# Attention 0 takes its key-side fills by head half, with four take-outs; clearing in pieces, router weights by themselves

## The edit

The k fills of attention 0 come in the order: heads 0-7 (quads 0 and 1) of query half 0, heads 0-7 of query half 1, then heads 8-15 of both. The q fills keep their order. Bank 6 is taken out four times, 256 columns each, and a token half is finished after two of these. The three clearings of GpSimd (`mx`, `attn`, `v_st`) become six pieces placed in the list, the first behind the first normalised tokens. The router weights get a load, a tile and a cut of their own. A sigmoid on ScalarE stands at the start. Fillers are fewer, and the slots of nearly all steps are other ones, in all stages.

```diff
+K_ITEMS = [ITEMS.index((h, 2 * pr + odd)) for pr in range(2) for h in range(2) for odd in range(2)]
-    for blocks in (((0, 1),) if h == 0 else ((0, 1), (2, 3))):
+for i in K_ITEMS:
+    for blocks in (((0, 1),) if ITEMS[i][0] == 0 else ((0, 1), (2, 3))):
         K_FILLS += [(i, hp, blocks) for hp in range(2)]
...
     "start": (
-        ("ln", 0, 0, 4, 10, 4, 2, 13, 7),
+        ("ln", 0, 0, 2, 2, 3, 3, 4, 5),
...
     "attn0": (
...
-        ("end0", 1, 0, 39, 33, 46, 42, 48, 47),
-        ("ln", 2, 0, 47, 52, 50, 54, 52, 50),
-        ("route", 2, 0, 57, 57, 58, 58, 57, 58, 58, 57, 58),
+        ("end0", 1, 0, 35, 30, 40, 41, 42, 43),
+        ("ln", 2, 0, 43, 42, 43, 46, 45, 44),
+        ("route", 2, 0, 46, 46, 48, 46, 42, 50, 57, 50, 50),
...
-FILL_ORDER = "qqqqkkqkqkqqkqkqqkqkqqkkqkqqkqqqkkkqkqkqqkkkkkkk"
+FILL_ORDER = "qqqqqqkkqkqkqqqqqkqkqqqkkqkkqqkkqkkkqqqkkkkkkkkk"
...
-PV0_AT = (11, 11, 19, 24, 26, 34, 36, 39, 42, 47, 49, 49)
-TAKE0_AT = (24, 38, 51)
+PV0_AT = (14, 14, 24, 29, 32, 35, 40, 40, 45, 47, 53, 53)
+TAKE0_AT = (14, 35, 41, 58)
...
-TAKE_AFTER = (3, 7, 11)
+TAKE_AFTER = (1, 5, 7, 11)
...
-        WARM = {("turn", 0, 1): 12, ("turn", 2, 0): 10, ("wT", 0, 0): 10, ("wT", 2, 0): 12, ("logits", 2, 0): 4, ("proj", 1, 1): 24,
+        WARM = {("turn", 2, 0): 6, ("wT", 2, 0): 6, ("proj", 1, 1): 24,
                 ("max_turn", 0): 12, ("max_turn", 1): 8, ("down", 2, 0, 1): 12, ("down", 2, 0, 2): 12, ("down", 2, 1, 1): 12, ("proj", 4, 1): 10}
...
-            if quad % 2 == 0 and blocks[0] == 0 and (i == 0 or h == 1):
+            if quad % 2 == 0 and blocks[0] == 0:
                 wait_bank(eng, 6)
-            at0 = HALF * (quad // 2)
+            at0 = HALF * h
...
+            pr, h = divmod(turn, 2)
             if turn == 0:
                 eng.wait_ge(mx_zeroed, 2)
-                parts = [mem0.attn[:, pr, 0:n, 0:2 * HD] for pr in range(2)]
-                dve_take(eng, mem0, turn, 0, S, True, parts)
-            else:
-                dve_take(eng, mem0, turn, HALF * (turn - 1), HALF, True, [mem0.attn[:, turn - 1, n:2 * n, 0:2 * HD]])
+            dve_take(eng, mem0, turn, HALF * h, HALF, True, [mem0.attn[:, pr, n * h:n * (h + 1), 0:2 * HD]])
...
-                eng.wait_ge(attn_ready, 3 + vt.c)
+                eng.wait_ge(attn_ready, 2 * vt.c + 2)
...
+        def pool_zero(eng, piece):
+
+            if piece == 0:
+                eng.wait_ge(xnT_lo_ready, 1)
+                eng.memset(mem0.mx[:, :, :].bitcast(F32), 0.0).then_inc(mx_zeroed, 1)
+            elif piece == 1:
+                eng.memset(mem0.attn[:, :, :, :], 0.0).then_inc(mx_zeroed, 1)
+            else:
+                nt = piece - 2
+                eng.memset(v_st[:, nt, :, :, :], 0.0).then_inc(v_zeroed, 1)
...
+            eng.dma_start(wr[:, :], w0[:, WR * P:WR * P + E0]).then_inc(wr_in, 16)
             sp_load(eng, 0)
...
+            eng.activation(ve0[:, :], mhalf[:, :], ACT.Sigmoid)
             eng.wait_ge(consts_in, 16)
             eng.activation(ident_r[:, :], stage[:, 3, C_ID:C_ID + P], ACT.Copy).then_inc(const_ready, 1)
+            eng.wait_ge(wr_in, 16)
+            eng.activation(wr_hi[:, :], wr[:, :], ACT.Copy).then_inc(wr_hi_ready, 1)
```

More of the change, by code:

```diff
@@ L212 @@
     "start": (
-        ("ln", 0, 0, 4, 10, 4, 2, 13, 7),
-        ("cut", 0, "dve", 5, 6, 4),
-        ("cut", 1, "dve", 0, 8, 6),
+        ("ln", 0, 0, 2, 2, 3, 3, 4, 5),
+        ("cut", 0, "dve", 9, 3, 0),
+        ("cut", 1, "dve", 2, 7, 12),
     ),
     "ffn0 0 0": (
[L218 to L223, removed]
@@ L224 @@
-        ("cut", 7, "pool", 11, 11, 12),
-        ("cut", 8, "pool", 6, 2, 9),
-        ("raw", 1, "sp", 0),
[L227 to L232, removed]
+        ("route", 0, 0, 0, 0, 0, 0, 0, 0, 0, 0, 0),
+        ("cut", 2, "pool", 0, 0, 0),
+        ("cut", 3, "dve", 0, 1, 1),
+        ("cut", 4, "pool", 1, 1, 1),
@@ L233 @@
+        ("cut", 5, "dve", 6, 8, 10),
+        ("cut", 6, "pool", 10, 10, 12),
+        ("cut", 7, "pool", 12, 10, 19),
+        ("cut", 8, "pool", 9, 4, 12),
+        ("raw", 1, "sp", 0),
+        ("raw", 2, "sp", 4),
+        ("raw", 3, "sp", 7),
+        ("raw", 4, "sp", 6),
+        ("ln", 0, 1, 0, 0, 1, 3, 1, 6),
+        ("route", 0, 1, 10, 11, 11, 14, 4, 14, 15, 7, 10),
+        ("spread", 0, 0, 1, 5),
     ),
     "ffn0 0 1": (
-        ("tail0", 0, 0, 0, 0, 0, 0, 1, 0),
-        ("ln", 1, 0, 1, 1, 3, 5, 5, 5),
@@ L237 @@
[L237 to L241, removed]
+        ("tail0", 0, 0, 0, 1, 1, 1, 2, 1),
+        ("ln", 1, 0, 2, 2, 3, 5, 5, 7),
+        ("qkv", 1, 0, 2, 10, 10, 9, 11, 12, 12, 16, 12, 14, 15, 13, 14, 14, 16, 16, 16, 18, 19, 20, 22, 28, 19),
+        ("cut", 9, "pool", 6, 5, 4),
@@ L242 @@
+        ("cut", 10, "pool", 10, 17, 4),
+        ("cut", 11, "dve", 13, 16, 19),
+        ("spread", 0, 1, 11, 23),
     ),
     "ffn0 2 0": (
[L244 to L247, removed]
+        ("end0", 1, 1, 0, 4, 6, 6, 8, 8),
+        ("ln", 2, 1, 8, 7, 9, 12, 12, 11),
+        ("route", 2, 1, 13, 14, 14, 18, 25, 38, 32, 38, 38),
+        ("load", 12, "sp", 6),
@@ L248 @@
         ("load", 13, "sp", 6),
[L249 to L259, removed]
+        ("load", 14, "sp", 3),
+        ("load", 15, "sp", 7),
@@ L260 @@
+        ("cut", 12, "dve", 8, 8, 7),
+        ("cut", 13, "dve", 9, 8, 7),
+        ("cut", 14, "pool", 8, 3, 8),
+        ("cut", 15, "pool", 11, 9, 8),
+        ("cut", 16, "pool", 11, 10, 9),
+        ("cut", 17, "pool", 12, 10, 15),
+        ("cut", 18, "dve", 15, 14, 23),
+        ("cut", 19, "pool", 14, 13, 15),
+        ("spread", 2, 0, 6, 13),
     ),
     "ffn0 2 1": (
-        ("tail0", 2, 0, 1, 1, 1, 2, 4, 1),
-        ("ln", 3, 0, 1, 6, 5, 7, 7, 7),
-        ("route", 3, 0, 9, 9, 9, 11, 11, 12, 14, 15, 18),
@@ L265 @@
[L265 to L274, removed]
+        ("tail0", 2, 0, 0, 1, 1, 1, 1, 0),
+        ("ln", 3, 0, 2, 3, 3, 5, 7, 7),
+        ("route", 3, 0, 9, 9, 9, 12, 12, 22, 20, 22, 30),
@@ L275 @@
+        ("cut", 20, "pool", 0, 0, 0),
+        ("cut", 21, "pool", 0, 0, 0),
+        ("cut", 22, "pool", 4, 3, 0),
+        ("cut", 23, "pool", 2, 1, 7),
+        ("cut", 24, "pool", 8, 3, 14),
+        ("cut", 25, "pool", 9, 4, 10),
+        ("cut", 26, "pool", 9, 7, 19),
+        ("cut", 27, "dve", 25, 36, 27),
+        ("cut", 28, "pool", 18, 26, 22),
+        ("spread", 2, 1, 6, 7),
     ),
     "ffn1 3 0": (
-        ("tail0", 2, 1, 1, 1, 1, 1, 3, 1),
-        ("ln", 3, 1, 8, 10, 12, 14, 13, 13),
@@ L279 @@
[L279 to L282, removed]
+        ("tail0", 2, 1, 0, 0, 0, 0, 1, 1),
+        ("ln", 3, 1, 1, 0, 6, 8, 8, 9),
+        ("route", 3, 1, 14, 14, 16, 18, 19, 26, 30, 42, 45),
+        ("cut", 29, "pool", 15, 17, 35),
+        ("cut", 30, "pool", 1, 23, 25),
+        ("cut", 31, "pool", 11, 10, 20),
     ),
     "ffn1 3 1": (
-        ("tail1", 3, 0, 2, 2, 2, 2, 3, 2, 2, 3, 2, 6, 6),
@@ L286 @@
-        ("ln", 4, 0, 7, 7, 7, 11, 11, 10),
-        ("qkv", 4, 0, 11, 13, 17, 18, 20, 20, 20, 21, 20, 20, 21, 24, 26, 26, 30, 30, 31, 37, 32, 36, 39, 34, 36),
+        ("tail1", 3, 0, 2, 2, 2, 2, 2, 1, 2, 3, 6, 7, 8),
+        ("ln", 4, 0, 8, 12, 12, 14, 14, 13),
+        ("qkv", 4, 0, 13, 16, 15, 15, 20, 20, 20, 21, 22, 22, 21, 22, 27, 27, 30, 30, 31, 38, 31, 38, 40, 32, 41),
     ),
     "ffn1 5 0": (
-        ("end1", 4, 1, 2, 3, 4, 4, 4, 6, 9, 12),
-        ("ln", 5, 1, 12, 13, 14, 17, 17, 16),
@@ L292 @@
-        ("route", 5, 1, 20, 20, 19, 22, 22, 28, 27, 13, 20),
+        ("end1", 4, 1, 0, 3, 3, 5, 5, 3, 7, 12),
+        ("ln", 5, 1, 13, 13, 14, 17, 16, 16),
+        ("route", 5, 1, 18, 19, 23, 25, 27, 31, 31, 16, 25),
     ),
     "ffn1 5 1": (
-        ("tail1", 5, 0, 0, 0, 1, 4, 4, 4, 4, 6, 5, 10, 24),
+        ("tail1", 5, 0, 1, 2, 3, 4, 4, 1, 2, 4, 5, 10, 18),
         ("store", 5, 0, 11),
@@ L299 @@
         ("tail0", 0, 1, 1, 1, 1, 0, 2, 1),
-        ("ln", 1, 1, 1, 3, 3, 4, 1, 4),
-        ("qkv", 1, 1, 0, 5, 5, 5, 6, 5, 6, 5, 8, 6, 6, 9, 8, 8, 9, 9, 9, 12, 9, 10, 12, 13, 13),
-        ("end0", 1, 0, 39, 33, 46, 42, 48, 47),
-        ("ln", 2, 0, 47, 52, 50, 54, 52, 50),
-        ("route", 2, 0, 57, 57, 58, 58, 57, 58, 58, 57, 58),
-        ("bias", 1, 0, 4),
-        ("bias", 1, 1, 4),
+        ("ln", 1, 1, 1, 3, 2, 7, 5, 5),
+        ("qkv", 1, 1, 3, 7, 7, 6, 8, 7, 7, 9, 11, 7, 9, 11, 10, 11, 12, 10, 12, 14, 13, 18, 17, 15, 15),
@@ L307 @@
+        ("end0", 1, 0, 35, 30, 40, 41, 42, 43),
+        ("ln", 2, 0, 43, 42, 43, 46, 45, 44),
+        ("route", 2, 0, 46, 46, 48, 46, 42, 50, 57, 50, 50),
+        ("bias", 1, 0, 6),
+        ("bias", 1, 1, 7),
     ),
     "attn1": (
[L309 to L314, removed]
@@ L315 @@
-        ("ln", 5, 0, 28, 31, 29, 32, 31, 31),
-        ("route", 5, 0, 33, 35, 33, 36, 35, 37, 43, 31, 31),
+        ("tail1", 3, 1, 0, 0, 0, 0, 0, 0, 0, 1, 0, 2, 1),
+        ("ln", 4, 1, 4, 2, 4, 5, 4, 4),
+        ("qkv", 4, 1, 3, 6, 5, 6, 6, 5, 7, 7, 7, 7, 8, 8, 9, 8, 8, 9, 8, 11, 11, 14, 10, 7, 8),
+        ("bias", 4, 0, 0),
```

(91 more changed lines are left out.)

## The computation

```python
x = x + 0.5 * L0_ffn(layernorm(x))   # 32 experts of 64, 8 chosen, and a shared one
x = x + L0_attn(layernorm(x))        # causal softmax attention
x = x + 0.5 * L0_ffn(layernorm(x))
x = x + 0.5 * L1_ffn(layernorm(x))   # 8 experts of 512, 2 chosen
x = x + L1_attn(layernorm(x))        # relu attention, its own layernorm
x = x + 0.5 * L1_ffn(layernorm(x))
```

```python
def to_heads(t):
    return t.reshape(b, s, H, HD).transpose(0, 2, 1, 3)    # H = 16, HD = 8
scores = jnp.einsum('bhqd,bhkd->bhqk', Q, K) * scale       # causal
weights = softmax(where(mask, -1000000.0, scores))
attn = jnp.einsum('bhqk,bhkd->bhqd', weights, V)
attn = attn.reshape(b, s, D_OUT)                           # heads are not transposed back
return attn @ Wo + bo
```

```python
aff = sigmoid(x @ Wr + br); top_v, top_i = top_k(aff, 8); w = top_v / sum(top_v)
out = shared(x) + sum_e w_e * ((silu(x @ Wg_e + bg_e) * (x @ Wu_e + bu_e)) @ Wd_e + bd_e)
```

## Where the time went without the edit

| what | value |
|---|---|
| median of 3 runs | 370.55 us (369.98 to 372.5) |
| time of the profiled execution | 370.04 us |
| its span, slowest core (core 4) | 368.3 us |
| spans of the 8 cores | 362.7 to 368.3 us |
| TensorE busy | 320.7 us, 87% |
| VectorE busy | 249.2 us, 68% |
| ScalarE busy | 223.9 us, 61% |
| GpSimd busy | 96.5 us, 26% |
| chain that ended last | TensorE 62%, VectorE 14%, issue 8%, ScalarE 6%, DMA 5% |
| attention 0 | from about 73 to 135 us |

### Profiler output for the unedited kernel

How to read it: one execution, slowest core, us unless ns; L and a number is a source line. 1 busy time by engine, 2 the same in 40 slices (tenths; PEclk the granted TensorE clock), 3 DMA queues, 4 the chain that set the end, 5 groups by cost and what they waited for, 6 DMA issues and landing times.

```text
span 368.3 us, 7842 instructions; the slowest of 8 cores (362.7 to 368.3 us)
## 1 busy us (share of the span) xinstructions
PE 320.7 (87%) x2518; PEld 274.5 (75%) x2518; DVE 249.2 (68%) x687; ACT 223.9 (61%) x467; POOL 96.5 (26%) x119
## 2 busy tenths in 40 slices
PE   0878899978898888878788999999999998999995
PEld 0767789767666557777677899999867666989994
DVE  4464787763887733546677777978764746888884
ACT  3454555534543364127646689889879564877993
POOL 5122030021111130016432145542330030334243
PEclk9999999976999998989899999999999998999998
DMA  6487364000000010677483530130000000301200
GB/s 151 128 182 183 95 127 114 2 2 0 0 2 2 29 18 5 155 178 175 112 200 91 145 105 2 60 58 2 3 1 2 2 2 3 114 4 50 66 17 14
DMA packets 21448, 23.90 MB, mean 65 GB/s; under 512 B 3714, under 2 KB 17442, under 8 KB 21410
## 3 DMA queue, kind: packets, MB, share of 16 engines
q1 hardware_dynamic: 21410, 23.41, 26.0%
HBM read 22.46 MB, written 0.95 MB: 64 GB/s over the span
## 4 chain that ended last, share of the span: by engine, by line
PE 62%; DVE 14%; issue 8%; ACT 6%; DMA 5%; POOL 3%; SPq 1%; POOLq 0%; DVEq 0%; ACTq 0%
PE pair L581 9%; PE pair L583 8%; PE pair L582 8%; PE pair L696 7%; PE bank L877 4%; PE bank L581 3%; DMA wb<-weights 3%; PE pair L861 3%; PE bank L653 3%; PE bank L583 3%; PE bank L582 2%; PE pair L794 2%; DVE rmax L1241 2%; PE bank L846 2%; PE pair L825 2%
## 5 line engine op out<-in xcount | busy, mean ns | idle before, releaser
L581 PE MATMUL pair<-xnT_hi,w_hi 128*128 128x256 f32 x216 | 71.9, 333 | 3.1 <-DVE prod L1176 2.3
L582 PE MATMUL pair<-xnT_lo,w_hi 128*128 128x256 f32 x216 | 61.6, 285 | 0.0
L583 PE MATMUL pair<-xnT_hi,w_lo 128*128 128x256 f32 x216 | 61.6, 285 | 0.0
L1158 DVE TENSOR_TENSOR h_lo<-hid,h_hi 128x256 fp32r<-128x256 f32 x112 | 53.6, 510 | 8.5 <-ACT h_hi L979 8.3
L975 ACT ACTIVATE hid<-pair,bias 128x256 f32<-128x256 f32 x104 | 48.2, 474 | 7.7 <-PE pair L583 6.9
L971 ACT ACTIVATE gate<-pair,bias 128x256 f32<-128x256 f32 x64 | 29.3, 472 | 32.1 <-PE pair L583 29.1
L581 PEld LDWEIGHTS pair<-xnT_hi,w_hi 128*128 128x128 f32 x216 | 42.0, 194 | 5.3 <-DVE prod L1176 2.7
L696 PE MATMUL pair<-hid,w_down 128*128 128x256 f32 x128 | 39.1, 398 | 7.2 <-DVE hid L1152 7.2
L582 PEld LDWEIGHTS pair<-xnT_lo,w_hi 128*128 128x128 f32 x216 | 41.8, 194 | 1.1
L583 PEld LDWEIGHTS pair<-xnT_hi,w_lo 128*128 128x128 f32 x216 | 41.8, 193 | 0.0
L979 ACT ACTIVATE h_hi<-hid 128x256 fp32r<-128x256 f32 x96 | 39.2, 413 | 0.0
(11 more groups left out here) (181 smaller groups left out, 752.0 us busy)
## 6 DMA issues: line engine op xcount, KB each, us to landing
wb<-weights SPq DMA_DIRECT2D x32, 256.0 KB, 5.2
stage<-in_w SPq DMA_DIRECT2D x24, 256.0 KB, 5.1
wb<-weights SPq DMA_DIRECT2D x8, 512.0 KB, 5.8
w_down<-in_w SPq DMA_DIRECT2D x4, 256.0 KB, 8.3
stage<-in_wa SPq DMA_DIRECT2D x4, 256.0 KB, 5.1
heads<-aT SPq DMA_DIRECT2D x2, 256.0 KB, 3.7
x<-in_x SPq DMA_DIRECT2D x2, 128.0 KB, 3.8
row<-in_rows SPq DMA_DIRECT2D x1, 256.0 KB, 6.0
```

The costliest lines, as they stand in the source:

```text
L581: eng.matmul(o, w_hi_, v_hi, start=start, stop=False, **kw)
L582: eng.matmul(o, w_hi_, v_lo, start=False, stop=False, **kw)
L583: return eng.matmul(o, w_lo_, v_hi, start=False, stop=stop, **kw)
L1158: return eng.tensor_tensor(h_lo[:, m, :], hidden(vt, k), h_hi[:, m, :].bitcast(F32), ALU.subtract)
```

## Expected

The prediction took the kernel as bound by TensorE, busy 87% of the span, except where a serial chain starves it. Its sum was 370.5 - 1.5 - 5 - 3 + 2 = 363 us, range 358 to 369.

## Measured

New time over old: 0.9875, so faster.

The changed kernel takes 366.14 us (median of 4 runs, 366.03 to 366.79) against 370.57 us before (4 runs, 369.98 to 372.5): a ratio of 0.9875, 95% interval 0.9838 to 0.9913, or 4.4 us less. The forecast was 363 us. The profiled execution's slowest core (core 5) has a span of 364.1 us against 368.3.

A forecast was written before the change was run, and what follows sets the result against it.

The forecast's parts named there:

- the boundary gap closes (minus 5): Attention 0 to next expert stage: chain started two value products sooner hides behind the remaining fills; minus 5 us.
- the attention pays 2 us for it: Attention 0: query fills drawn forward on VectorE, nine key fills last, two more waits for the output bank; plus 2 us.
- the wait for the broadcast weights mostly goes (minus 3): Expert stage after attention 0: the 2.56 us wait for broadcast weights and what follows it mostly go; minus 3 us.
- an earlier router at the start gives 1.5 us: Start: clearing moved behind normalisation, router about 2.5 us sooner, part perhaps eaten by late broadcast weights; minus 1.5 us.
- The case for slower: Attention 0: query maxima starve keys, bank read four times, fewer fillers drop TensorE's clock; about 375 us; over 1% slower: 0.08.

## Afterwards

### Why the kernel gained 4.4 us, and what the forecast had right and wrong

**The main cause** is the order of the key fills and take-outs in attention 0. (A key fill makes scores that are exponentiated, a value product multiplies them with the values, and a take-out reads the sums from PSUM.) Output tokens 0 to 255 need only heads 0 to 7, and these are complete after 6 of 12 value products in place of 8. The chain from their take-out to the first expert product of the next stage (19.6 us before) begins 23.1 us ahead of the end of the value products in place of 11.7, so it hides behind the remaining fills. The 7.9 us between the last value product and the first expert product vanish. With this part alone the kernel before took 366.1 us, the same as with the whole change; with this part undone the changed kernel took 372.6 us, no faster than before (371.5 us on that chip). Both runs move the order, the slots around it and the boundary's fillers together; that the order does it is read from the traces. The fillers can explain at most 1.2 us of the gap on one core: for that long, in two places, a result was ready and the product that waits for it stood behind them.

**That the boundary gap closes (minus 5) and the attention pays 2 us for it:** right in mechanism and nearly in sum. The gap vanished (7.9 us on one core, 7.5 us as median), and the stretch from the end of stage 0 to the last value product grew by 5.2 us (61.8 to 67.0). Together that is minus 2.3 us where minus 3 was forecast. The forecast left some 2.7 us of real products standing in the gap; they moved in among the fills instead, so that the gain and the price both came out larger. Of the price, 3.1 us is busy time of TensorE and 2.4 us is idle time (medians); the wait for the row maxima, which the forecast had named, is 4.7 us in place of 2.3 on one core.

**That the wait for the broadcast weights mostly goes (minus 3):** right in size, but mostly for another reason, so this hit is in part luck. From the first expert product of stage 2 to the first weighted product it is 1.6 us less (8.5 to 7.0), and only 0.9 us of that is idle time. From the first expert product to the end of stage 2 the whole is 3.3 us less (67.3 to 64.0). With the attention part alone it is 2.6 us less, all of it in the first half of the stage: 0.7 us there is idle time of TensorE and 1.8 us is busy time, spent on the same products at a granted clock of 0.96 in place of 0.90. Why the clock was higher is not shown.

In sum the forecast had minus 6 us; the stretch from attention 0 to the end of stage 2 is 5.3 us shorter (136.5 to 131.1 us, medians of the cores), and the part alone took 4.6 us off the time.

The take-out to expert chain also grew, from 19.6 to 23.1 us: `aT_hi` was done at 125.7 us, but VectorE made `aT_lo` at 128.5, since the next take-out stood ahead of it in its order. This costs nothing, for the chain has no part of its own left on the path.

**That an earlier router at the start gives 1.5 us:** wrong, and this is the step that failed. The clearing did move off the normalisation (3.00 to 0.60 us), but ScalarE's copy of the normalised tokens stands behind a weight cut, which waits for its load until 8.15 us, and VectorE's `xnT_lo` behind that cut's low part. The router began at 10.77 us in place of 10.38 on one core, and attention 0 began 3.2 us later (72.2 against 68.9 us, medians). Only 0.4 us of that stands ahead of the first expert product; 1.2 us are lost in the first half of stage 0 and 1.8 us in the second. With the two steps put ahead of the cuts, the router began at 7.3 us on that core and the first expert product at 13.2 us in place of 16.0 (medians), but attention 0 still only at 69.7 us. With start and stage 0 as before and all the rest of the change, the kernel took 363.6 us (0.981 of before): near the forecast time, without the part that the forecast counted as a gain. In the second half of stage 0 TensorE waited 2.6 us for late weight cuts; with these cuts moved earlier other waits took their place, and which of the new slots cost the time is open. The forecast read durations of the chain, but not the order in which each engine is given its steps. The sigmoid table was off the path in any case: before, it was loaded at 9.79 us in 1.28 us, while ScalarE's sigmoid waited for TensorE until 13.08 us.

**What the forecast left out:** the slots of stages 3 to 5, taken as worth nothing. They are 3.1 us shorter; with them and the slots of the second half of stage 2 put back the kernel took 368.8 us (before on that chip 371.5). They cancel what start and stage 0 lose, which is why the attention part alone gives the same time as the whole change.

**The case for slower** (the row maxima starve the key fills, and fewer fillers let TensorE fall to its 1.2 GHz level) did not come at the boundary. The waits for the maxima grew by 2.4 us, a third of the gap, and the stretch at 141 us, granted 0.52 before, was granted 1.00, with real products in the fillers' place. Something like its second half did come, at a place that it did not name: at the start, where 22 fillers were taken out. There the last expert products of 0.41 us each stood at 25 to 27 us, before at 18 us at the latest, and behind them such a product took 0.28 us; from 21 to 31 us the granted clock was 0.83 on one core, 1.00 before. TensorE was busy with the real products of that half stage for 27.2 us in place of 24.5 (160 and 154 products). No run took out these fillers alone, so their share of the 3.4 us lost ahead of attention 0 is not shown.

The forecast's total (minus 7.5 us) was off by 3.1 us: it had the start 4.9 us too good (minus 1.5 forecast, plus 3.4 measured) and the boundary 0.7 us too good, and left out 3.1 us in stages 3 to 5. That makes 2.5 us; the other 0.6 us lies between the medians of the cores and the slowest core. The time came out near the forecast in part because the error at the start and the gain left out have opposite signs.

### What to carry to other kernels

Where a chain must run before the next stage can begin, find the smallest set of results that it needs and make those first: here eight heads of sixteen, because the reference's reshape puts them into one token half. Compare how long the chain is with how far ahead of the stage's end it starts; the gap is the difference. A shorter step gains nothing if the next one stands in its engine's queue behind work that waits for a DMA: read the order of each engine, not only the durations. Where fillers are taken out, look at what one real product takes behind that place, before and after. When a change moves slots everywhere, cut the trace at marks of the bottleneck engine in both kernels, as gains and losses of several us can cancel in the total.

### What the runs showed of the hardware

The two normalising instructions on VectorE took 2.74 and 2.94 us each, overlapping, beside GpSimd's clearings of 128x1024 and 128x2048 elements (5.70 to 6.66 and 6.59 to 8.40 us). They ended at 8.28 and 8.54 us, around the end of the second clearing and not between the two; with GpSimd idle both together took 0.60 us. The Trainium skill, "SBUF — State Buffer", section "SBUF: two separate sides", describes the port pair shared by VectorE and GpSimd as "an exclusive lock", which for a VectorE instruction in a two-port mode, or a GpSimd one, is held for the whole instruction by whichever starts first. By that rule VectorE is blocked for a whole clearing and not merely slowed, and the times of this trace fit it; which mode the two instructions ran in, no row shows.

Exponentials and sigmoids that interleave cost ScalarE table loads. Timeline of ScalarE in after at the end of attention 0:

```profile
135.29 1.28 ACT L937 ACT_TABLE_LOAD   x1
136.59 0.22 ACT L937 ACTIVATE aff<-bank 128x64 f32<-128x64 f32 x1
137.13 1.28 ACT L1032 ACT_TABLE_LOAD   x1 [0.32 <-PE pair L838]
```

Before, the sigmoid came after the last exponential, and one load fewer stood there.
